# Layer 3 attention: the mask of the transposed scores written by ScalarE instead of TensorE, and the output turned in the result bank

### Which function is being tuned?

```python
# layer 3, attention part: T = 256 tokens, H = 16 heads, D = 8
qkv = x @ W_attn + b_attn
q, k, v = jnp.split(qkv, 3, axis=-1)            # each to (B, H, T, D)
att = jnp.einsum('bhtd,bhsd->bhts', q, k) / jnp.sqrt(D)
att = att + _alibi_causal_mask(T, H, x.dtype)   # slopes below the diagonal, -inf above it
att = jax.nn.softmax(att, axis=-1)
y = jnp.einsum('bhts,bhsd->bhtd', att, v)
return y.transpose(0, 2, 1, 3).reshape(B, T, C) @ W_proj + b_proj
```

### Which lines change?

The first two transposed score banks of the layer (sequence 0, heads 0 and 1) are masked by TensorE as before. From then on ScalarE, once it has taken the exponents of a T bank, copies a constant of 128x384 (`later`: mask, zeros, mask) from SBUF into the same bank, and only then frees it; TensorE adds the next scores to what the bank holds. A new semaphore, `exponents`, counts the exponents alone; step O waits on it. The two Q steps become one: both halves of the output are transposed into `pY`, and ScalarE copies them with one instruction. The constant is loaded at the start with the others.

```diff
-RING = {"S": "S", ..., "T": "T", "Q": "T",
+RING = {"S": "S", ..., "T": "T", "Q": "Y",
...
-  frame += {LAG + 4: [("Q", 0)], LAG + 5: [("Q", 1)], LAG + 7: [("W", 0)], H - 1: [("w", 0)]}.get(h, [])
+  frame += {LAG + 5: [("Q", 0)], LAG + 7: [("W", 0)], H - 1: [("w", 0)]}.get(h, [])
...
+        later = sb("later", [P, 3 * P])
...
-                    elif kind == "W":
+                    elif kind in "QW":
                         yb = y_bank(l, local)
                         pe.wait_ge(s("Y_free"), PRIMED + use_y + local + 1 - Y_BANKS[l])
...
                         # TensorE, step T
-                        key_scores_mask(l, bank)
+                        if turn.n == 0 and k < 2:
+                            key_scores_mask(l, bank)
...
                         # TensorE, step O
-                        pe.wait_ge(s("T_free"), PRIMED + use_t + made)
+                        if l == 3:
+                            pe.wait_ge(s("exponents"), PRIMED + turn.count(H, made))
+                        else:
+                            pe.wait_ge(s("T_free"), PRIMED + use_t + made)
...
                         # TensorE, steps Q and W
                         pe.wait_ge(s("out_read"), PRIMED + turn.row())
-                        pe.transpose(bank[:, 0:P], ob[:, k, :], ident[:, :]).then_inc(s("T_full"), 1)
+                        for c in range(2):
+                            ins = pe.transpose(yb[:, c * P:(c + 1) * P], ob[:, c, :], ident[:, :])
+                        ins.then_inc(s("Y_full"), 1)
                     elif kind == "W":
-                        turned = [loc for kd, kk, loc in turn.steps if kd == "Q" and kk == 1][0]
-                        pe.wait_ge(s("T_free"), PRIMED + use_t + turned + 1)
...
                         # ScalarE, step T
                         n = 3 * P if l == 3 else 2 * T
-                        act.activation(pex[:, k % 8, 0:n], bank[:, 0:n], ACT.Exp).then_inc(s("T_free"), 1)
+                        ins = act.activation(pex[:, k % 8, 0:n], bank[:, 0:n], ACT.Exp)
+                        if l == 3:
+                            ins.then_inc(s("exponents"), 1)
+                            act.wait_ge(s("exponents"), PRIMED + turn.count(H, k + 1))
+                            ins = act.activation(bank[:, 0:n], later[:, :], ACT.Copy)
+                        ins.then_inc(s("T_free"), 1)
...
                         # ScalarE, step Q
-                        act.wait_ge(s("Y_full"), PRIMED + turn.use("Y"))
-                        act.activation(oT[:, k * P:(k + 1) * P], bank[:, 0:P], ACT.Copy).then_inc(s("T_free"), 1)
+                        act.wait_ge(s("Y_full"), PRIMED + turn.use("Y") + local + 1)
+                        act.activation(oT[:, :], y_bank(l, local)[:, 0:T], ACT.Copy).then_inc(s("Y_free"), 1)
...
+    c["c_later"] = np.concatenate([m.T, np.zeros((P, P), f), m.T], axis=1)
```

More of the change, by code:

```diff
@@ L103, in feed_forward_plan @@
     return pieces, nh, ny, need
-RING = {"S": "S", "M": "S", "V": "S", "P": "S", "R": "S", "Z": "S", "T": "T", "Q": "T",
+RING = {"S": "S", "M": "S", "V": "S", "P": "S", "R": "S", "Z": "S", "T": "T", "Q": "Y",
         "H": "H", "Y": "Y", "X": "H", "C": "S", "U": "S", "G": "T", "W": "Y", "O": "O", "J": "S"}
@@ L417, in build @@
             "ld_cst": [(onesr[:, :], d["c_ones"][0:1, :]), (onesm[:, :], d["c_ones"]),
-                       (maskb[:, :, :], d["c_mask"]), (identb[:, :], d["c_identb"]), (rank[:, :, :], d["c_rank"]),
+                       (maskb[:, :, :], d["c_mask"]), (identb[:, :], d["c_identb"]), (later[:, :], d["c_later"]), (rank[:, :, :], d["c_rank"]),
                        (tri[:, :], d["c_tri"]), (rope0[:, :, :], d["c_rope0"]),
@@ L1242, in take_turn @@
                         dve.wait_ge(s("S_full"), PRIMED + use_s + local + 1)
-                    elif RING.get(kind) == "Y":
+                    elif RING.get(kind) == "Y" and kind != "Q":
                         yb = y_bank(l, local)
```

### What does the profiler show before the change?

The page is one execution under the profiler, slowest core; times in us unless marked ns, Lnnn a source line. Parts: engine busy times, 40 slices in busy tenths (PEclk is TensorE's granted clock), DMA queues, the critical chain, the costliest instruction groups (busy, mean ns, idle before and its releaser), DMA issues.

```text
span 1959.0 us, 43262 instructions
## 1 busy us (share of the span) xinstructions
PE 1598.2 (82%) x12679; PEld 1010.7 (52%) x12679; DVE 1199.3 (61%) x3418; ACT 765.1 (39%) x1715; POOL 406.0 (21%) x520
## 2 busy tenths in 40 slices
PE   4367899999775759999995688988883699999998
PEld 4123566666422258878884245555541245555554
DVE  6635555655665567666666456666652767777774
ACT  1022354454332314333331155555551334444444
POOL 2453200100445201111113610000024210000000
PEclk9986899999877759999995689999996889999999
DMA  8131375665221000000000223333331011111110
GB/s 247 52 127 40 102 216 168 183 208 169 66 58 55 5 1 1 1 0 0 0 1 23 98 80 117 116 118 118 118 94 34 20 39 50 46 46 47 44 43 15
DMA packets 136539, 145.10 MB, mean 74 GB/s; under 512 B 15176, under 2 KB 118400, under 8 KB 136192
## 3 DMA queue, kind: packets, MB, share of 16 engines
q1 hardware_dynamic: 104192, 106.20, 18.1%
q10 hardware_dynamic: 26112, 25.17, 4.4%
q0 software_dynamic: 6144, 12.60, 2.1%
HBM read 104.65 MB, written 39.52 MB: 74 GB/s over the span
## 4 chain that ended last, share of the span: by engine, by line
PE 58%; DVE 21%; issue 12%; another core or an unknown queue 4%; DMA 2%; DVEq 1%; POOL 1%; ACT 1%; SPq 0%; ACTq 0%; POOLq 0%
PE pO L709 8%; PE pH L603 6%; PE pT_ L577 6%; PE pY L611 6%; PE pH L509 5%; DVE X L1322 4%; DVE mx L1288 4%; PE pT_ L575 3%; PE pS L656 3%; PE pS L678 3%; PE pS L542 2%; DVE stk L1295 2%; PE pT_ L493 2%; PE pT_ L560 2%
## 5 line engine op out<-in xcount | busy, mean ns | idle before, releaser
L823 ACT ACTIVATE pex<-pT_ 128x512 f32<-128x512 f32 (+1 forms) x768 | 427.9, 562 | 601.9 <-PE pT_ L577 263.4
L1288 DVE TENSOR_REDUCE mx<-pS 128x2 f32<-128x512 f32 x512 | 346.5, 689 | 194.8 <-PE pS L554 94.9
L577 PE MATMUL pT_<-stk 32*128 32x256 f16 x1024 | 203.8, 289 | 97.4 <-DVE mx L1288 43.1
L554 PE MATMUL pS<-stk 32*128 32x256 f16 x1024 | 213.8, 297 | 23.9 <-DVEq L1032 17.6
L709 PE MATMUL pO<-pex,va 128*9 128x256 f32 (+1 forms) x3072 | 204.4, 387 | 2.0 <-ACT pex L823 2.0
L816 ACT ACTIVATE wb<-pH,b 128x256 f32<-128x256 f32 x256 | 107.5, 471 | 190.3 <-PE pH L509 190.3
L577 PEld LDWEIGHTS pT_<-stk 32*128 32x128 f16 x1024 | 55.4, 93 | 226.4 <-issue 88.8
L910 POOL CAST qk<-qkf 128x512 f16<-128x512 f32 x48 | 29.8, 621 | 634.0 <-DVE qkf L1264 323.3
L828 ACT ACTIVATE xts<-pO 128x256 f32<-128x256 f32 x192 | 74.0, 385 | 178.2 <-PE pO L709 127.6
L509 PE MATMUL pH<-XT,w 128*128 (+1 forms) x512 | 135.2, 387 | 0.0
L603 PE MATMUL pH<-xsT,wb 128*128 128x128 f32 x888 | 130.1, 291 | 1.8 <-ACT hbs L794 1.8
(11 more groups left out here) (191 smaller groups left out, 2810.7 us busy)
## 6 DMA issues: line engine op xcount, KB each, us to landing
wb<-in_w SPq DMA_DIRECT2D x111, 514.0 KB
stk<-packed_qk ACTq DMA_DIRECT2D x96, 256.0 KB, 2.7
packed_qk<-qk SPq DMA_DIRECT2D x144, 128.0 KB, 2.0
xsb<-sorted_x SPq DMA_DIRECT2D x111, 64.0 KB, 3.3
sorted_y<-ysb SPq DMA_DIRECT2D x111, 64.0 KB, 3.0
sorted_x<-wb SPq DMA_DIRECT2D x3, 1536.0 KB, 12.9
X<-in_x SPq DMA_DIRECT2D x4, 512.0 KB, 6.2
w<-in_w SPq DMA_DIRECT2D x2, 1024.0 KB, 6.7
```

What stands on the lines that cost most here:

```text
L554: return pe.matmul(bank[:, part * T:(part + 1) * T], stk[rows, side, j, part * P:(part + 1) * P], stk[rows, side, j, T:2 * T], start=True, ...
L577: return pe.matmul(bank[:, part * T:(part + 1) * T], key, stk[rows, side, j, 0:T], start=True, stop=True)
L823: act.activation(pex[:, k % 8, 0:n], bank[:, 0:n], ACT.Exp).then_inc(s("T_free"), 1)
L1288: ins = dve.tensor_reduce(mx[:, :, j, col], bank.rearrange("p (c n) -> p c n", c=2), AX.X, ALU.max)
```

### What were the times without the change?

| | |
|---|---|
| median of 3 runs | 1965.66 us (1962.24 to 1966.97) |
| profiled execution | 1960.8 us, span in the trace 1959.0 us |
| TensorE clock granted, mean of the span | 0.902 |
| busy over the span | TensorE 82%, its weight load 52%, VectorE 61%, ScalarE 39%, GpSimd 21% |

### What happened to the run time?

Run time went up by 0.7%.

The changed kernel takes 1978.4 us (median of 10 runs, 1974.41 to 1988.16), the kernel before 1966.53 us (median of 10, 1959.94 to 1969.21). The ratio is 1.007, with a 95% interval of 1.005 to 1.0089. The forecast was 1949 us.

A forecast was written before the change was run, and what follows sets the result against it. The prediction took TensorE to bound layer 3's turns. Gains of 23 us (matmuls) and 6 us (waits), less 10 us (VectorE) and 2 us (ScalarE), gave near 17 us: 1949 us, range 1930 to 1971 us.

The forecast's parts named there:

- TensorE bounds the turns at full clock, 23.6 us each: Layer 3's 16 turns: TensorE, busy 38 of every 40 us at full clock, is the bound; one turn takes 23.6 us.
- 254 removed mask matmuls bring 23 us, less 10 us that VectorE takes back: TensorE, layer 3: about 70% of 254 matmuls count, some 0.13 us each, 23 us; VectorE's reductions may take back about 10.
- The waits for ScalarE's exponents behind the output transposes go, 6 us: Layer 3's score bank: its waits for exponents behind the output transposes, 5.5 us in 260, go; some 6 us gained.
- The copies fit into ScalarE's idle time, and so cost 2 us: ScalarE: 175 copies of about 0.5 us fit into 105.9 us of waiting; late banks, tanh and O copies cost 2 us.
- The rival: Layer 3's turns: freed bank or late tanh stalls TensorE, net loss, about 1978 us; chance 0.19 of slower by over 0.3%.

### Why was the prediction wrong?

The main cause of the 12 us is where ScalarE's copy stands: between the exponents and the release of their bank. With mask matmul and output transposes alike, a copy of the same size into the bank made the kernel 1975.3 us, and a copy into a tile of its own behind the release 1968.8 us, against 1967.2 us for the kernel before on the same chip. In the 15 turns between the layer's first and last feed-forward output that is 356.8 us against 349.6 us in the traces. With 128 columns copied in place of 384, 282 ns in place of 494, the changed kernel's ratio to the kernel before fell from 1.007 to 1.0014. Heads are counted below by their place behind a feed-forward output: head 3 is the first of a sequence and head 5 its third.

Point by point:

- **TensorE bounds the turns at full clock, 23.6 us each.** Right: a steady turn took 23.7 us. But it is the bound only between waits: in every turn it stops for banks that VectorE or ScalarE hold, and those stops decide what a removed matmul is worth.
- **254 removed mask matmuls bring 23 us, less 10 us that VectorE takes back.** The 13 us that this leaves are too high even without any copy. With no mask matmul and no copy, in a kernel that leaves the scores unmasked, the 15 turns took 340.0 us against 349.6 with the matmul, a gain of 9.6 us, and the whole kernel 1960.9 us against 1967.3; in the traces the layer's first turn gave 3.4 us of that gain back (23.5 us against 20.1). In a steady turn the missing matmul gave about 0.11 us at eight of 16 heads, as estimated for one, but four heads took 0.11 us back each, while the row mask's waits for VectorE's maxima grew from 25.9 to 34.6 us in 260. And 3.6 of the 9.6 us came in the last turn alone, where most heads have no row mask. Beside the copy the matmul was worth still less: 355.5 us without it against 356.8 with it.
- **The waits for ScalarE's exponents behind the output transposes go, 6 us.** Wrong. With the moved transposes alone the wait for exponents shrank from 5.5 to 2.4 us in 260, but that left the kernel at 1967.3 us, and their turns at 349.6 us against 348.6. The row mask's waits for VectorE's maxima grew from 21.7 to 25.9 us meanwhile, and the head behind the two transposes, which now stand in one place, came 0.11 us later per turn (1.99 us against 1.88).
- **The copies fit into ScalarE's idle time, and so cost 2 us.** This is the step that failed. That the copies fit was right (85.0 us for 172 copies, 58 us of waiting for scores left; ScalarE busy for 29 of 40 us, where over 80% was forecast), and ScalarE's occupation is in fact free: 175 copies beside the bank cost nothing measurable. But the cost of the copy was sized by an average, 1.5 us from scores to a free bank against 1.47 us between heads; that a bank comes late "only where heads follow closely" was said, and put at next to nothing. The heads are not evenly spaced: in each turn some follow each other after 0.5 to 0.7 us. There ScalarE does exponents, copy, exponents, copy, and the second bank comes two copies of 0.49 us late, not one: from the scores of head 1 to its free bank it took 1.84 us, against 0.86 us before, and another 0.43 us from there to the scores of head 3, which needs that bank. Before, head 3 stood 1.95 us behind head 1, so the 2.27 us (1.84 + 0.43) no longer fit in. With the copy in place, heads 3 and 5 came 0.98 and 0.96 us behind their neighbours, without it and without the matmul 0.60 and 0.49. The copy cost 7.2 us in 15 turns beside the mask matmul and 15.5 us without it (355.5 - 340.0), 3.4 us of these in the last turn (17.41 us against 13.97).
- **Not in the sum: the clock in the layer's first turn.** The layer starts with TensorE at half clock, 1.2 GHz. In the changed kernel's trace the clock rose, fell back to half behind a stretch in which TensorE was busy for 3.67 of 5 us, and was full again only in the 5 us after the next; that turn took 21.4 us where it took 18.5 before. With the mask matmul back in the first turn alone it took 18.2 us. On the total time that kernel is 10.1 us above the kernel before, measured on another chip, and the changed kernel 11.9 us, with intervals of the ratios that overlap (1.0042 to 1.007, and 1.005 to 1.0089). So some 2 to 3 us of the 12 are likely to be the clock's, but only the traces show it, one of each kernel.
- **The rival: a freed bank or a late tanh stalls TensorE by a microsecond or more per turn above what is saved, and the time is 1978 us.** The late bank came out, no run singles out a late tanh. The size was smaller: a steady turn grew by 0.5 us over the kernel before (24.24 us against 23.73). That the time still met 1978 us is in part luck, for it needed the slower first turn.

The sum of the traces in the forecast's own terms, for the 15 turns: the matmul gained 9.6 us in place of 13, the moved transposes lost 1.0 in place of gaining 6, and the copy cost 15.5 in place of 2. That makes 6.9 us lost. The first turn adds 2.9 and the rest of the span 1.5, which makes the 11.3 us between the two profiled executions (11.2 by their rounded spans).

### What carries over to other kernels?

An operation that is moved to an idle engine is not free if it stands between the last use of a buffer and its release. Compare the time from use to release, with all that the releasing engine has queued ahead, with the smallest distance of two uses of the same buffer in the timeline, not with the average. Before crediting a removed matmul, look at what the next one waits for: one that fills a wait for another engine has no price. In a stretch that starts at half clock it may even bring or keep the clock up, as the traces of the first turn suggest.

### What did the runs show of the hardware?

ScalarE wrote a constant of 128x384 from SBUF into PSUM in 494 ns and into SBUF in 516 ns; 128x128 into PSUM took 282 ns. So two thirds less data saves only 212 ns.

A mask matmul whose own record says 277 ns held up a head by 0.11 us where nothing else was awaited (head 1 at 0.60 us with it, 0.49 us without). In the layer's last turn, at heads whose scores follow one another without a row mask between them, it was 0.47 us (head 5 at 0.48 us with it, 0.01 us without).

TensorE's granted clock fell from full to half in the middle of the layer's first turn, and stayed up in the same turn with 14 mask matmuls more. The Trainium skill, in TensorE: Matmul & The Clock Gate, Part 1, What's actually happening, says that the gate is set "based on how busy the PE has been recently" and passes half or all of the pulses. The rows agree with the second, as stretches stand at 0.50 and at 1.00; the first they can't confirm, for the clock fell behind 3.67 busy us of 5 and stayed at 1.00 with 3.45 of 5.

Once more, in the kernel with the short copy, the clock dipped within steady turns; a stretch of its windows:

```profile
1670.00:1680.00 10.00, 9.09 (x98) 5.26 (x95) 7.05 (x23) 7.15 (x20) 0.00 (x0) 1.00 0.19 63
1680.00:1690.00 10.00, 8.58 (x60) 5.00 (x58) 5.76 (x18) 4.91 (x14) 2.11 (x3) 0.86 0.00 0
1690.00:1700.00 10.00, 9.11 (x96) 5.11 (x95) 7.10 (x22) 6.00 (x17) 0.00 (x0) 0.97 0.27 79
```

That turn took 25.3 us, the turns on either side 23.4; why the clock fell there was not tried.
